# A GRU over 64 steps: the transpose of the new state moved from VectorE's block transpose and block moves to TensorE

## The chip, the cores and the metric

The kernel runs on one core of one Trainium2 chip. The metric is the device time of an execution in microseconds. Three runs of the kernel before gave a median of 1099.85 us (1099.21 to 1102.57).

## The reference

A GRU cell is scanned over 64 time steps for a batch of 128 rows with a state of 512 elements, in float32, and the input is added to every new state:

```python
def cell(h, x):
    gi = x @ W_ih + b_ih            # 512 -> 3 * 512
    gh = h @ W_hh + b_hh
    i_r, i_z, i_n = jnp.split(gi, 3, axis=-1)
    h_r, h_z, h_n = jnp.split(gh, 3, axis=-1)
    r = jax.nn.sigmoid(i_r + h_r)
    z = jax.nn.sigmoid(i_z + h_z)
    n = jnp.tanh(i_n + r * h_n)
    h_new = (1.0 - z) * n + z * h
    return (h_new, h_new)
...
x = x + swapaxes(scan(cell, cond_2048, swapaxes(x, 0, 1)))   # x: [128, 64, 512]
```

## The kernel before

**Tiles.** The batch is the partition dimension of the gates and of the state `h` (128 rows by 512 columns). A product with the weights needs the state turned round: `hT` holds the state with its 512 elements as four chunks of 128 partitions by 128 batch rows. The input comes from memory already turned, and the output is stored turned, so `hT` is also what the output is made of.

**Precision.** Each operand is split into a rounded part and a rest, both of type fp32r: `hT_hi` and `hT_lo`, `x_hi` and `x_lo`, and the weights once at the start. `products` (L210 to L215) makes one chunk's product in three matmuls of 128x128 by 128x512: hi by hi, hi by lo, lo by hi. A gate's product over four chunks is 12 matmuls, and a step has six such groups (three gates of the state, three of the input): 72 matmuls.

**The order on TensorE** is written out by hand (`step`, L243 to L260): the state products of this step in the order r, n, z, and then the input products of the next step in the order r, z, n. The input products don't need the new state; while they run, VectorE and ScalarE make it. The first state product of the next step waits for `hT_lo_ready` (L229). PSUM has two banks each for r and z and one each for the input's and the state's part of n, six of eight.

**The state's way in a step.** VectorE adds biases and combines (L409 to L433), ScalarE does sigmoid, tanh and sigmoid (L319 to L323). L433 writes `h`. Then `transpose_state` (L372): VectorE's transpose works in blocks of 32x32, so `hT_blocks` has each block turned but in its old place (L374), and 16 block moves put them into place, nine on VectorE (L382) and seven on ScalarE (L291). ScalarE rounds the two halves of `hT` (L296, `round_state`), VectorE makes the rests (L388, `split_state`), and adds the input to `hT` for the output (L441), which the SP queue stores (L187). The SP queue also loads the input four steps ahead (L167).

**The loops.** Each engine runs four steps, a loop of 14 turns of four steps, and four last steps. The last step of all (`last_step`, L443) makes its output from `h` itself and transposes nothing, so 63 steps transpose. At the start the SP queue loads weights, the first state in both forms (`hT` and `h[1]`) and the inputs of steps 1 to 3. Every engine waits on semaphores by hand; there is no planner.

Of the kernel before, what the change touches and what calls it, by code (L numbers as in the profile page):

```python
# [24 lines left out]

P = 128
UNROLL = 4
B = 32
VECTOR_MOVES = 9
GATE_R, GATE_Z, GATE_N = range(3)  # L30
STATE_ORDER = (GATE_R, GATE_N, GATE_Z)


def build(nc, x_t, x_last, cond, cond_t, w_ih, w_hh, b_ih, b_hh, out_t):
    f32 = mybir.dt.float32
    f32r = mybir.dt.float32r
    ALU = mybir.AluOpType
# [12 lines left out]
    with ExitStack() as ctx:  # L50
        def sb(name, shape, dt=f32):
            return ctx.enter_context(nc.sbuf_tensor(name, shape, dt))

        def bank(name):
            return ctx.enter_context(nc.psum_tensor(name, [P, D], f32))
# [18 lines left out]
        x_lo = [sb(f"x_lo{s}", [P, D], f32r) for s in range(2)]  # L74

        h = [sb(f"h{s}", [P, D]) for s in range(2)]
        hT_blocks = sb("hT_blocks", [P, D])
        hT = sb("hT", [P, D])
        hT_hi = sb("hT_hi", [P, D], f32r)
        hT_lo = sb("hT_lo", [P, D], f32r)  # L80

# [10 lines left out]
        ps_z = [bank(f"ps_z{s}") for s in range(2)]  # L92
        ps_in = bank("ps_in")
        ps_hn = bank("ps_hn")

# [34 lines left out]
        h_less_n_ready = sem("h_less_n_ready")  # L132
        z_part_ready = sem("z_part_ready")
        h_ready = sem("h_ready")
        blocks_ready = sem("blocks_ready")
        moved_by_vector = sem("moved_by_vector")
        moved_by_scalar = sem("moved_by_scalar")
        hT_hi_ready = [sem(f"hT_hi_ready{k}") for k in range(2)]
        hT_lo_ready = [sem(f"hT_lo_ready{k}") for k in range(2)]
        out_ready = sem("out_ready")  # L140
# [1 line left out]
        halves = [slice(0, HALF), slice(HALF, D)]  # L142
        w_raw, w_hi, w_lo = (wi_raw, wh_raw), (wi_hi, wh_hi), (wi_lo, wh_lo)


        moves = [(q, a) for q in range(P // B) for a in range(P // B)]

        def block_move(q, a):

            to = hT[a * B:(a + 1) * B, :].rearrange("p (c n) -> p c n", c=C)[:, :, q * B:(q + 1) * B]  # L150
            return to, hT_blocks[q * B:(q + 1) * B, :].rearrange("p (c n) -> p c n", c=C)[:, :, a * B:(a + 1) * B]

        def chunks_of(tensors, n):

# [9 lines left out]
        @block.sync  # L164
        def _(sp):
            def load_x(t, u):
                sp.dma_start(x_raw[u][:, :], x_t[bass.ds(t, 1), :, :].rearrange("a p n -> p (a n)")  # L167
                             ).then_inc(x_loaded[u], 16)

            def load_piece(n):  # L170
                hh, g, c0, c1 = pieces[n]
                rows = (w_ih, w_hh)[hh][c0 * P:c1 * P, g * D:(g + 1) * D]
                sp.dma_start(chunks_of(w_raw, n), rows.rearrange("(c p) n -> p c n", p=P)
                             ).then_inc(w_loaded[n], 16)

            for n in range(input_pieces):
                load_piece(n)
            sp.dma_start(hT[:, :], cond_t[:, :]).then_inc(cond_t_loaded, 16)
            for n in range(input_pieces, len(pieces)):
                load_piece(n)  # L180
            sp.dma_start(h[1][:, :], cond[:, :]).then_inc(cond_loaded, 16)
            for u in range(1, UNROLL):
                load_x(u, u)

            def step(t, u, more):
                sp.wait_ge(out_ready, t + 1)
                sp.dma_start(out_t[bass.ds(t, 1), :, :].rearrange("a p n -> p (a n)"), out_sb[u % 2][:, :]  # L187
                             ).then_inc(out_stored[u % 2], 16)
                if more:
                    load_x(t + UNROLL, u)  # L190

            for u in range(UNROLL):
                step(u, u, True)
            with sp.Fori(1, TURNS - 1) as turn:
                for u in range(UNROLL):
                    step(turn * UNROLL + u, u, True)
            for u in range(UNROLL - 1):
                step(LAST_BLOCK + u, u, False)
                if u == 0:
                    sp.dma_start(x_raw[0][:, :], x_last[:, :]).then_inc(x_last_loaded, 16)  # L200
            for k in range(2):
                sp.wait_ge(out_ready, T + k)
                sp.dma_start(out_t[T - 1, :, halves[k]], out_sb[1][:, halves[k]]).then_inc(out_stored[1], 16)
            sp.wait_ge(out_stored[0], 16 * (T // 2))
            sp.wait_ge(out_stored[1], 16 * (T // 2 + 1))
# [3 lines left out]
        def _(pe):  # L209
# [23 lines left out]
                return last  # L233


            pe.wait_ge(x_hi_ready, 1)
            pe.wait_ge(x_lo_ready, 1)
            input_products(GATE_R, ps_r[0], 0, True)
# [4 lines left out]
            def step(t, u, first_step=False, more=True):  # L243
                s, nxt = u % 2, (u + 1) % 2
                for g in STATE_ORDER:
                    if g == GATE_N and not first_step:
                        pe.wait_ge(ghn_ready, t)
                    out, ready = {GATE_R: (ps_r[s], r_sum_ready), GATE_Z: (ps_z[s], z_sum_ready),
                                  GATE_N: (ps_hn, hn_sum_ready)}[g]
                    state_products(g, out, t, first_step).then_inc(ready, 1)  # L250
                if more:
                    pe.wait_ge(x_hi_ready, t + 2)
                    pe.wait_ge(x_lo_ready, t + 2)
                    if not first_step:
                        pe.wait_ge(pre_r_ready, t)
                        pe.wait_ge(pre_z_ready, t)
                    input_products(GATE_R, ps_r[nxt], nxt, False)
                    input_products(GATE_Z, ps_z[nxt], nxt, False)
                    pe.wait_ge(gin_ready, t + 1)
                    input_products(GATE_N, ps_in, nxt, False).then_inc(in_sum_ready, 1)  # L260

# [10 lines left out]
        def _(act):  # L272
# [9 lines left out]
                act.wait_ge(x_loaded[v], block_start * (16 // UNROLL) + 16)  # L282
                nc.scalar.activation(x_hi[v % 2][:, :], x_raw[v][:, :], ACT.Copy).then_inc(x_hi_ready, 1)  # L283

            def move_blocks(t, first_step):
                act.wait_ge(blocks_ready, t + 1)
                if not first_step:
                    act.wait_ge(out_ready, t)
                for q, a in moves[VECTOR_MOVES:]:
                    to, what = block_move(q, a)  # L290
                    last = nc.scalar.activation(to, what, ACT.Copy)  # L291
                last.then_inc(moved_by_scalar, 1)

            def round_state():
                for k in range(2):
                    nc.scalar.activation(hT_hi[:, halves[k]], hT[:, halves[k]], ACT.Copy  # L296
                                         ).then_inc(hT_hi_ready[k], 1)

            def round_piece(n):
# [4 lines left out]
            for n in range(input_pieces):  # L304
                round_piece(n)
            act.wait_ge(cond_t_loaded, 16)
            round_state()
            for n in range(input_pieces, len(pieces)):
                round_piece(n)
            round_x(0, 1)  # L310

            def step(base, u, first_step=False, more_x=True):
                t = base + u
                if more_x:
                    act.wait_ge(in_sum_ready, t + 1)
# [5 lines left out]
                nc.scalar.activation(n_gate[:, :], n_gate[:, :], ACT.Tanh).then_inc(n_ready, 1)  # L321
                act.wait_ge(pre_z_ready, t + 1)
                nc.scalar.activation(z_gate, pre_z, ACT.Sigmoid).then_inc(z_ready, 1)  # L323
                move_blocks(t, first_step)
                act.wait_ge(moved_by_vector, t + 1)
                act.wait_ge(moved_by_scalar, t + 1)
                round_state()

            for u in range(UNROLL):
                step(0, u, first_step=u == 0)  # L330
            with act.Fori(1, TURNS - 1) as turn:
                for u in range(UNROLL):
                    step(turn * UNROLL, u)
# [32 lines left out]
        def _(dve):  # L366
# [2 lines left out]
                nc.vector.tensor_tensor(chunks_of(w_lo, n), chunks_of(w_raw, n), chunks_of(w_hi, n).bitcast(f32),  # L369
                                        ALU.subtract).then_inc(w_lo_ready, 1)  # L370

            def transpose_state(t, s, first_step):  # L372
                dve.wait_ge(h_ready, t + 1)
                nc.vector.transpose(hT_blocks[:, :], h[s][:, :]).then_inc(blocks_ready, 1)  # L374
                dve.wait_ge(blocks_ready, t + 1)
                if first_step:
                    dve.wait_ge(hT_lo_ready[1], 1)
                else:
                    dve.wait_ge(out_ready, t)
                for q, a in moves[:VECTOR_MOVES]:  # L380
                    to, what = block_move(q, a)
                    last = nc.vector.tensor_copy(to, what)  # L382
                last.then_inc(moved_by_vector, 1)

            def split_state(count):
                for k in range(2):
                    dve.wait_ge(hT_hi_ready[k], count)
                    nc.vector.tensor_tensor(hT_lo[:, halves[k]], hT[:, halves[k]],  # L388
                                            hT_hi[:, halves[k]].bitcast(f32), ALU.subtract
                                            ).then_inc(hT_lo_ready[k], 1)  # L390

            nc.vector.memset(table_probe[:, 0:1], 0.0).then_inc(probe_ready, 1)
            for n in range(input_pieces):
                split_piece(n)
            split_state(1)
            for n in range(input_pieces, len(pieces)):
                split_piece(n)
            dve.wait_ge(bias_ready, 1)
# [21 lines left out]
            def step(base, u, first_ring=False):  # L420
# [10 lines left out]
                tt(h_less_n[:, :], z_gate, h_less_n[:, :], mult).then_inc(z_part_ready, 1)  # L431
                dve.wait_ge(z_part_ready, t + 1)
                tt(h[s][:, :], n_gate[:, :], h_less_n[:, :], add).then_inc(h_ready, 1)  # L433
                transpose_state(t, s, first_ring and u == 0)
                split_state(t + 2)
                dve.wait_ge(moved_by_vector, t + 1)
                dve.wait_ge(moved_by_scalar, t + 1)

                if not (first_ring and u < 2):
                    dve.wait_ge(out_stored[s], base * 8 + u // 2 * 16)  # L440
                tt(out_sb[s][:, :], hT[:, :], x_raw[u][:, :], add).then_inc(out_ready, 1)  # L441

            def last_step():  # L443

# [59 lines left out]
```

## Time and profile before

| | |
|---|---|
| runs, median of 3 | 1099.85 us (1099.21 to 1102.57) |
| profiled execution: span, first to last instruction | 1097.2 us |
| median of the runs less that span | 2.65 us |
| TensorE, matmuls in flight | 1079.5 us (98%), 4608 matmuls |
| TensorE, weight loads | 867.8 us (79%), 4608 loads |
| VectorE | 665.8 us (61%) |
| ScalarE | 358.4 us (33%) |
| GpSimd | 89.7 us (8%) |
| mean granted TensorE clock | 0.997 |

Of the profiled execution only the span is recorded; its own time is taken as the span and the 2.65 us around it. PE is TensorE's matmul, PEld its weight load (which lies beside matmuls), DVE VectorE, ACT ScalarE, POOL GpSimd, SPq the queue of SyncE that issues DMAs. A matmul's record is longer than its share of the engine, since matmuls are pipelined: the pace is read from the distance between starts. L213 and the like are lines of the kernel.

### The profile page before, as it was taken

The page shows a single profiled execution, that of the slowest core. Times are in us where ns is not written, and L with a number is a line of the kernel's source. Part 1 is how long each engine was busy: PE and PEld are TensorE (multiplying, and loading weights), DVE is VectorE, ACT ScalarE, POOL GpSimd, SP SyncE. Part 2 cuts the span into 40 slices and gives each one's busy share as a digit, 9 for nine tenths or more (in the row PEclk, how much of TensorE's full clock was granted, in tenths as well). Part 3 has the DMA queues.
Part 4 walks back from the last instruction along what each step waited for, and adds up shares of the span by engine and source line. Part 5 has one row for each costly group of instructions (what it writes and reads, how often), then busy time and mean ns, then how long its engine had stood idle before and what let it go on. Part 6 is the DMA issues. An engine that isn't in the chain of part 4 may idle for free.

```text
span 1097.2 us, 12989 instructions
## 1 busy us (share of the span) xinstructions
PE 1079.5 (98%) x4608; PEld 867.8 (79%) x4608; DVE 665.8 (61%) x1419; ACT 358.4 (33%) x844; POOL 89.7 (8%) x71
## 2 busy tenths in 40 slices
PE   6999999999999999999999999999999999999997
PEld 5788888888888888888888888888888888888886
DVE  6656556566566565565665655655656656556565
ACT  6323233233232332332332323323323333233232
POOL 2200000000000000000000000000000000000000
PEclk9999999999999999999999999999999999999999
DMA  7010010110110101101101001011011010110100
GB/s 287 20 39 29 30 39 19 38 38 19 38 35 22 38 20 38 38 19 38 38 19 38 29 28 38 19 38 38 19 38 38 19 38 25 33 38 19 38 30 20
DMA packets 22352, 40.81 MB, mean 37 GB/s; under 512 B 2370, under 2 KB 2626, under 8 KB 22340
## 3 DMA queue, kind: packets, MB, share of 16 engines
q1 hardware_dynamic: 22192, 40.38, 10.9%
q10 hardware_dynamic: 148, 0.27, 0.1%
q8 instruction: 7, 0.11, 0.0%
q14 instruction: 5, 0.04, 0.0%
HBM read 23.87 MB, written 16.78 MB: 37 GB/s over the span
## 4 chain that ended last, share of the span: by engine, by line
PE 97%; issue 2%; POOL 1%; DMA 0%; DVE 0%; ACT 0%; DVEq 0%; POOLq 0%
PE ps_r L213 11%; PE ps_r L214 11%; PE ps_r L215 11%; PE ps_z L215 11%; PE ps_z L214 11%; PE ps_z L213 11%; PE ps_hn L215 5%; PE ps_in L215 5%; PE ps_in L214 5%; PE ps_hn L214 5%; PE ps_hn L213 5%; PE ps_in L213 5%; DMA x_raw<-x_t 0%; POOL bh L355 0%; POOL x_lo L349 0%
## 5 line engine op out<-in xcount | busy, mean ns | idle before, releaser
L291 ACT ACTIVATE hT<-hT_blocks 32x128 f32<-32x128 f32 x441 | 135.6, 307 | 149.4 <-DVE hT_blocks L374 144.9
L349 POOL TENSOR_TENSOR x_lo<-x_raw,x_hi 128x512 fp32r<-128x512 f32 x64 | 82.6, 1292 | 945.4 <-ACT x_hi L283 945.4
L382 DVE COPY hT<-hT_blocks 32x128 f32<-32x128 f32 x567 | 123.2, 217 | 8.9
L413 DVE TENSOR_TENSOR scratch<-ps_hn,bh 128x512 f32<-128x512 f32 x64 | 44.3, 692 | 132.8 <-PE ps_hn L215 132.8
L411 DVE TENSOR_TENSOR scratch<-ps_r,bi 128x512 f32<-128x512 f32 x64 | 44.3, 692 | 132.8 <-PE ps_r L215 132.8
L321 ACT ACTIVATE n_gate<-n_gate 128x512 f32<-128x512 f32 x63 | 39.9, 633 | 226.3 <-DVE n_gate L418 226.3
L213 PE MATMUL ps_r<-wi_hi,x_hi 128*128 128x512 f32 x256 | 102.8, 402 | 10.0 <-DVE wi_lo L369 7.5
L213 PE MATMUL ps_r<-wh_hi,hT_hi 128*128 128x512 f32 x256 | 101.4, 396 | 1.8 <-DVE wh_lo L369 1.8
L214 PE MATMUL ps_r<-wi_lo,x_hi 128*128 128x512 f32 x256 | 102.6, 401 | 0.0
L215 PE MATMUL ps_r<-wi_hi,x_lo 128*128 128x512 f32 x256 | 102.5, 400 | 0.0
L215 PE MATMUL ps_r<-wh_hi,hT_lo 128*128 128x512 f32 x256 | 101.3, 396 | 0.0
L215 PE MATMUL ps_in<-wi_hi,x_lo 128*128 128x512 f32 x256 | 101.2, 396 | 0.0
L215 PE MATMUL ps_z<-wh_hi,hT_lo 128*128 128x512 f32 x256 | 101.2, 396 | 0.0
L215 PE MATMUL ps_z<-wi_hi,x_lo 128*128 128x512 f32 x256 | 101.2, 396 | 0.0
L213 PE MATMUL ps_in<-wi_hi,x_hi 128*128 128x512 f32 x256 | 101.2, 396 | 0.0
L214 PE MATMUL ps_in<-wi_lo,x_hi 128*128 128x512 f32 x256 | 101.2, 396 | 0.0
L213 PE MATMUL ps_hn<-wh_hi,hT_hi 128*128 128x512 f32 x256 | 101.2, 396 | 0.0
L214 PE MATMUL ps_hn<-wh_lo,hT_hi 128*128 128x512 f32 x256 | 101.2, 396 | 0.0
L215 PE MATMUL ps_hn<-wh_hi,hT_lo 128*128 128x512 f32 x256 | 101.2, 396 | 0.0
L213 PE MATMUL ps_z<-wh_hi,hT_hi 128*128 128x512 f32 x256 | 101.2, 396 | 0.0
L214 PE MATMUL ps_z<-wh_lo,hT_hi 128*128 128x512 f32 x256 | 101.2, 396 | 0.0
L214 PE MATMUL ps_z<-wi_lo,x_hi 128*128 128x512 f32 x256 | 101.2, 395 | 0.0
(56 smaller groups left out, 1726.4 us busy)
## 6 DMA issues: line engine op xcount, KB each, us to landing
x_raw<-x_t SPq DMA_DIRECT2D x63, 256.0 KB, 2.7
out_t<-out_sb SPq DMA_DIRECT2D x63, 256.0 KB, 2.0
wi_raw<-w_ih SPq DMA_DIRECT2D x4, 512.0 KB, 7.7
wh_raw<-w_hh SPq DMA_DIRECT2D x4, 512.0 KB, 10.9
wi_raw<-w_ih SPq DMA_DIRECT2D x4, 256.0 KB, 4.3
wh_raw<-w_hh SPq DMA_DIRECT2D x4, 256.0 KB, 10.3
x_raw<-x_t ACTq DMA_DIRECT2D x1, 256.0 KB, 4.1
hT<-cond_t SPq DMA_DIRECT2D x1, 256.0 KB, 8.9
```

What stands on the lines that cost most here:

```text
L213: nc.tensor.matmul(out[:, :], a_hi[:, rows], w_hi[:, g, c, :], start=first, stop=False)
L214: nc.tensor.matmul(out[:, :], a_hi[:, rows], w_lo[:, g, c, :], start=False, stop=False)
L215: return nc.tensor.matmul(out[:, :], a_lo[:, rows], w_hi[:, g, c, :], start=False, stop=last)
L291: last = nc.scalar.activation(to, what, ACT.Copy)
L321: nc.scalar.activation(n_gate[:, :], n_gate[:, :], ACT.Tanh).then_inc(n_ready, 1)
L349: nc.gpsimd.tensor_tensor(x_lo[v % 2][:, :], x_raw[v][:, :], x_hi[v % 2][:, :].bitcast(f32), ALU.subtract).then_inc(x_lo_ready, 1)
L382: last = nc.vector.tensor_copy(to, what)
L411: tt(pre_r, ps_r[s][:, :], bi[:, columns(GATE_R)], add).then_inc(pre_r_ready, 1)
L413: tt(ghn, ps_hn[:, :], bh[:, columns(GATE_N)], add).then_inc(ghn_ready, 1)
```

## The change

The new state is transposed by four TensorE transposes of 128x128 into two PSUM banks, two transposes in each (`turn_state`). They stand between the z and the n input products of the step, after waits for the identity (first step) or for the output of the step before, and for `h`. VectorE's block transpose, `hT_blocks` and all sixteen block moves are gone. ScalarE's rounding, VectorE's rest and the output's add read the two PSUM banks in place of `hT`; the add is in two halves. `hT` in SBUF remains for the first state alone. The identity is a new input of 128x128, loaded by the SP queue between the first state and the inputs of steps 1 to 3. PSUM is then in use to its last bank.

```diff
+        identity = sb("identity", [P, P])
+        ps_hT = [bank(f"ps_hT{k}") for k in range(2)]
...
             sp.dma_start(h[1][:, :], cond[:, :]).then_inc(cond_loaded, 16)
+            sp.dma_start(identity[:, :], ident[:, :]).then_inc(identity_loaded, 16)
...
+            def turn_state(t, s, first_step):
+
+                if first_step:
+                    pe.wait_ge(identity_loaded, 16)
+                else:
+                    pe.wait_ge(out_ready, t)
+                pe.wait_ge(h_ready, t + 1)
+                for c in range(C):
+                    cols = slice(c * P, (c + 1) * P)
+                    here = slice(c % HC * P, (c % HC + 1) * P)
+                    last = nc.tensor.transpose(ps_hT[c // HC][:, here], h[s][:, cols], identity[:, :])
+                    if c % HC == HC - 1:
+                        last.then_inc(turned[c // HC], 1)
...
                     input_products(GATE_R, ps_r[nxt], nxt, False)
                     input_products(GATE_Z, ps_z[nxt], nxt, False)
+                    turn_state(t, s, first_step)
                     pe.wait_ge(gin_ready, t + 1)
                     input_products(GATE_N, ps_in, nxt, False).then_inc(in_sum_ready, 1)
...
-            def move_blocks(t, first_step):
-                act.wait_ge(blocks_ready, t + 1)
-                if not first_step:
-                    act.wait_ge(out_ready, t)
-                for q, a in moves[VECTOR_MOVES:]:
-                    to, what = block_move(q, a)
-                    last = nc.scalar.activation(to, what, ACT.Copy)
-                last.then_inc(moved_by_scalar, 1)
-
-            def round_state():
+            def round_state(src, count=None):
                 for k in range(2):
-                    nc.scalar.activation(hT_hi[:, halves[k]], hT[:, halves[k]], ACT.Copy
+                    if count is not None:
+                        act.wait_ge(turned[k], count)
+                    nc.scalar.activation(hT_hi[:, halves[k]], src[k], ACT.Copy
                                          ).then_inc(hT_hi_ready[k], 1)
...
-                move_blocks(t, first_step)
-                act.wait_ge(moved_by_vector, t + 1)
-                act.wait_ge(moved_by_scalar, t + 1)
-                round_state()
+                round_state([bank_[:, 0:HALF] for bank_ in ps_hT], t + 1)
...
-            def transpose_state(t, s, first_step):
-                dve.wait_ge(h_ready, t + 1)
-                nc.vector.transpose(hT_blocks[:, :], h[s][:, :]).then_inc(blocks_ready, 1)
-                dve.wait_ge(blocks_ready, t + 1)
-                if first_step:
-                    dve.wait_ge(hT_lo_ready[1], 1)
-                else:
-                    dve.wait_ge(out_ready, t)
-                for q, a in moves[:VECTOR_MOVES]:
-                    to, what = block_move(q, a)
-                    last = nc.vector.tensor_copy(to, what)
-                last.then_inc(moved_by_vector, 1)
...
-                    nc.vector.tensor_tensor(hT_lo[:, halves[k]], hT[:, halves[k]],
+                    nc.vector.tensor_tensor(hT_lo[:, halves[k]], src[k],
                                             hT_hi[:, halves[k]].bitcast(f32), ALU.subtract
                                             ).then_inc(hT_lo_ready[k], 1)
...
-                tt(out_sb[s][:, :], hT[:, :], x_raw[u][:, :], add).then_inc(out_ready, 1)
+                tt(out_sb[s][:, halves[0]], ps_hT[0][:, 0:HALF], x_raw[u][:, halves[0]], add)
+                tt(out_sb[s][:, halves[1]], ps_hT[1][:, 0:HALF], x_raw[u][:, halves[1]], add).then_inc(out_ready, 1)
```

## Rows read from the trace of the kernel before

**Rows 1.** The page: busy us, share of the span, instructions of each engine

```profile
PE 1079.5 (98%) x4608; PEld 867.8 (79%) x4608; DVE 665.8 (61%) x1419; ACT 358.4 (33%) x844; POOL 89.7 (8%) x71
```

**Rows 2.** The page: chain that ended last, shares of the span by engine

```profile
PE 97%; issue 2%; POOL 1%; DMA 0%; DVE 0%; ACT 0%; DVEq 0%; POOLq 0%
```

**Rows 3.** Groups by form: busy us, mean ns of one, idle before and its releasers

```profile
L291 ACT ACTIVATE hT<-hT_blocks 32x128 f32<-32x128 f32 x441 | 135.6, 307 | 149.4 <-DVE hT_blocks L374 144.9
L382 DVE COPY hT<-hT_blocks 32x128 f32<-32x128 f32 x567 | 123.2, 217 | 8.9
L213 PE MATMUL ps_r<-wi_hi,x_hi 128*128 128x512 f32 x256 | 102.8, 402 | 10.0 <-DVE wi_lo L369 7.5 <-POOL x_lo L349 2.5
...
L213 PE MATMUL ps_r<-wh_hi,hT_hi 128*128 128x512 f32 x256 | 101.4, 396 | 1.8 <-DVE wh_lo L369 1.8
...
L388 DVE TENSOR_TENSOR hT_lo<-hT,hT_hi 128x256 fp32r<-128x256 f32 x128 | 48.7, 422 | 44.3 <-ACT hT_hi L296 44.3
...
L374 DVE STREAM_TRANSPOSE hT_blocks<-h 128x512 f32<-128x512 f32 x63 | 44.8, 711 | 2.1
...
L441 DVE TENSOR_TENSOR out_sb<-hT,x_raw 128x512 f32<-128x512 f32 x63 | 43.1, 685 | 0.0
```

**Rows 4.** Windows, one step: us, busy of PE, PEld, DVE, ACT, POOL, clock, DMA

```profile
500.39:517.19 16.80, 16.80 (x73) 13.52 (x72) 10.16 (x22) 5.41 (x13) 1.30 (x1) 1.00 0.09 31
```

**Rows 5.** Timeline, the same step: start us, us, engine line, operation, [idle before]

```profile
505.57 0.69 DVE L433 TENSOR_TENSOR h<-n_gate,h_less_n 128x512 f32<-128x512 f32 x1
...
507.05 2.22 ACT L291 ACTIVATE hT<-hT_blocks 32x128 f32<-32x128 f32 x7 [2.30 <-DVE hT_blocks L374]
...
508.56 0.40 PE L215 MATMUL ps_z<-wi_hi,x_lo 128*128 128x512 f32 x1
508.56 0.19 PEld L213 LDWEIGHTS ps_in<-wi_hi,x_hi 128*128 128x128 f32 x1
508.79 0.40 PE L213 MATMUL ps_in<-wi_hi,x_hi 128*128 128x512 f32 x1
...
509.26 0.40 PE L215 MATMUL ps_in<-wi_hi,x_lo 128*128 128x512 f32 x1
...
509.36 0.73 ACT L296 ACTIVATE hT_hi<-hT 128x256 fp32r<-128x256 f32 x2
...
509.81 0.76 DVE L388 TENSOR_TENSOR hT_lo<-hT,hT_hi 128x256 fp32r<-128x256 f32 x2 [0.70 <-ACT hT_hi L296]
...
511.36 0.19 PEld L213 LDWEIGHTS ps_r<-wh_hi,hT_hi 128*128 128x128 f32 x1
```

**Rows 6.** Timeline, TensorE restarting after an idle stretch at the start

```profile
18.82 0.19 PEld L213 LDWEIGHTS ps_r<-wh_hi,hT_hi 128*128 128x128 f32 x1 [1.26 <-issue]
18.85 0.47 PE L213 MATMUL ps_r<-wh_hi,hT_hi 128*128 128x512 f32 x1 [0.85 <-DVE wh_lo L369]
18.93 0.19 PEld L214 LDWEIGHTS ps_r<-wh_lo,hT_hi 128*128 128x128 f32 x1
19.16 0.39 PE L214 MATMUL ps_r<-wh_lo,hT_hi 128*128 128x512 f32 x1
...
19.39 0.40 PE L215 MATMUL ps_r<-wh_hi,hT_lo 128*128 128x512 f32 x1
```

**Rows 7.** Timeline, the first step's input products and its new state

```profile
31.17 0.47 PE L213 MATMUL ps_r<-wi_hi,x_hi 128*128 128x512 f32 x1 [2.49 <-POOL x_lo L349]
...
33.12 0.63 PE L213 MATMUL ps_r<-wi_hi,x_hi 128*128 128x512 f32 x1
...
34.82 0.63 PE L214 MATMUL ps_r<-wi_lo,x_hi 128*128 128x512 f32 x1
...
35.71 0.69 DVE L433 TENSOR_TENSOR h<-n_gate,h_less_n 128x512 f32<-128x512 f32 x1
```

**Rows 8.** Timeline at the start: the loads of x, and their rounding

```profile
13.48 1.90 SPq L167 DMA_DIRECT2D x_raw<-x_t  x3
...
23.27 1.34 ACT L283 ACTIVATE x_hi<-x_raw 128x512 fp32r<-128x512 f32 x2 [0.72 <-DMA x_raw<-x_t]
```

More of the change, by code:

```diff
@@ L27, with build @@
 UNROLL = 4
-B = 32
-VECTOR_MOVES = 9
 GATE_R, GATE_Z, GATE_N = range(3)
 STATE_ORDER = (GATE_R, GATE_N, GATE_Z)
-def build(nc, x_t, x_last, cond, cond_t, w_ih, w_hh, b_ih, b_hh, out_t):
+def build(nc, x_t, x_last, cond, cond_t, w_ih, w_hh, b_ih, b_hh, ident, out_t):
     f32 = mybir.dt.float32
@@ L76, in build @@
         h = [sb(f"h{s}", [P, D]) for s in range(2)]
-        hT_blocks = sb("hT_blocks", [P, D])
         hT = sb("hT", [P, D])
+        identity = sb("identity", [P, P])
         hT_hi = sb("hT_hi", [P, D], f32r)
@@ L134, in build @@
         h_ready = sem("h_ready")
-        blocks_ready = sem("blocks_ready")
-        moved_by_vector = sem("moved_by_vector")
-        moved_by_scalar = sem("moved_by_scalar")
+        identity_loaded = sem("identity_loaded")
+        turned = [sem(f"turned{k}") for k in range(2)]
         hT_hi_ready = [sem(f"hT_hi_ready{k}") for k in range(2)]
@@ L143, in build @@
         w_raw, w_hi, w_lo = (wi_raw, wh_raw), (wi_hi, wh_hi), (wi_lo, wh_lo)
[L146 to L151, printed above, removed]
         def chunks_of(tensors, n):
@@ L306, in _ @@
             act.wait_ge(cond_t_loaded, 16)
-            round_state()
+            round_state([hT[:, cols] for cols in halves])
             for n in range(input_pieces, len(pieces)):
@@ L310, in _, with step @@
             round_x(0, 1)
-            def step(base, u, first_step=False, more_x=True):
+            def step(base, u, more_x=True):
                 t = base + u
@@ L323, in step @@
                 nc.scalar.activation(z_gate, pre_z, ACT.Sigmoid).then_inc(z_ready, 1)
-                move_blocks(t, first_step)
-                act.wait_ge(moved_by_vector, t + 1)
-                act.wait_ge(moved_by_scalar, t + 1)
-                round_state()
+                round_state([bank_[:, 0:HALF] for bank_ in ps_hT], t + 1)
             for u in range(UNROLL):
-                step(0, u, first_step=u == 0)
+                step(0, u)
             with act.Fori(1, TURNS - 1) as turn:
@@ L370, in split_piece, with split_state @@
                                         ALU.subtract).then_inc(w_lo_ready, 1)
-            def transpose_state(t, s, first_step):
-                dve.wait_ge(h_ready, t + 1)
-                nc.vector.transpose(hT_blocks[:, :], h[s][:, :]).then_inc(blocks_ready, 1)
-                dve.wait_ge(blocks_ready, t + 1)
-                if first_step:
-                    dve.wait_ge(hT_lo_ready[1], 1)
-                else:
-                    dve.wait_ge(out_ready, t)
-                for q, a in moves[:VECTOR_MOVES]:
-                    to, what = block_move(q, a)
-                    last = nc.vector.tensor_copy(to, what)
-                last.then_inc(moved_by_vector, 1)
-            def split_state(count):
+            def split_state(src, count):
                 for k in range(2):
                     dve.wait_ge(hT_hi_ready[k], count)
-                    nc.vector.tensor_tensor(hT_lo[:, halves[k]], hT[:, halves[k]],
+                    nc.vector.tensor_tensor(hT_lo[:, halves[k]], src[k],
                                             hT_hi[:, halves[k]].bitcast(f32), ALU.subtract
@@ L394, in _ @@
                 split_piece(n)
-            split_state(1)
+            split_state([hT[:, cols] for cols in halves], 1)
             for n in range(input_pieces, len(pieces)):
@@ L433, in step @@
                 tt(h[s][:, :], n_gate[:, :], h_less_n[:, :], add).then_inc(h_ready, 1)
[L434 to L437, printed above, removed]
+                split_state([bank_[:, 0:HALF] for bank_ in ps_hT], t + 2)
                 if not (first_ring and u < 2):
                     dve.wait_ge(out_stored[s], base * 8 + u // 2 * 16)
-                tt(out_sb[s][:, :], hT[:, :], x_raw[u][:, :], add).then_inc(out_ready, 1)
+                tt(out_sb[s][:, halves[0]], ps_hT[0][:, 0:HALF], x_raw[u][:, halves[0]], add)
+                tt(out_sb[s][:, halves[1]], ps_hT[1][:, 0:HALF], x_raw[u][:, halves[1]], add).then_inc(out_ready, 1)
             def last_step():
@@ L494 @@
         "b_hh": np.ascontiguousarray(inputs["L0_cond_b_hh"]),
+        "ident": np.eye(P, dtype=np.float32),
     }
```

## The prediction

> **What bounds the kernel now.** I read the busy shares first. TensorE has a matmul in flight for 1079.5 us of a span of 1097.2 us, VectorE is busy for 61% and ScalarE for 33% [rows 1]. A share of busy time is not yet a bound, so the chain of waits comes next: of the work that ended last, 97% of the span is TensorE and 2% issue, and VectorE and ScalarE have 0% [rows 2]. Third come the groups of instructions with the idle time ahead of them. The reader should look at the last column: TensorE stood idle for 10.0 us ahead of the first input products and 1.8 us ahead of the first state products, all at the start, while weights were still being split [rows 3]. Every other group of matmuls has 0.0 there. So inside the 63 repeated steps TensorE never waits for the state.
>
> Last I read one step in order of time. From the first z product of one step to that of the next it is 16.80 us, with the granted clock at 1.00 (2.4 GHz) [rows 4]. A step has 72 matmuls (six groups of 12), so one costs 16.80 / 72 = 0.2333 us. The whole: 64 x 72 = 4608 matmuls x 0.2333 = 1075.2 us, and the rest of the span is the start and the tail.
>
> The state's way lies beside this. In that step h is written at 505.57 + 0.69 = 506.26. VectorE transposes it, both engines move blocks, ScalarE rounds two halves (509.36 to 510.09) and VectorE subtracts (509.81 to 510.57). TensorE needs the result at its first state product, whose weights load at 511.36 [rows 5]. The state is ready 0.8 us early. That is the slack that the removed work had; making it larger gives nothing.
>
> **The change, part by part.**
>
> *Removed from VectorE and ScalarE.* Each of 63 steps loses a block transpose (711 ns), nine copies of 217 ns and seven of 307 ns [rows 3]. VectorE drops 0.71 + 1.95 = 2.66 us a step, ScalarE 2.15 us. The chain has 0% of both, so I cost it at 0.
>
> *Output in two halves.* One add of 685 ns [rows 3] becomes two of 256 columns. By the 422 ns of the subtraction of that size that is 0.84 us, 0.16 us more, on an engine that then has 2.5 us a step more idle time. Cost 0. With the cover gone it would be 10 us.
>
> *Added to TensorE.* Four transposes a step in 63 steps (the last step makes none): 252 weight loads of 128x128 and 252 streams of 128 columns. They stand in TensorE's own order, between the z input products and the n input products, and nothing on TensorE runs beside them. All of their pace is on the path. The trace has no transpose and no matmul of 128 columns, so I bound the pace.
>
> From below: a stream of 512 columns takes 0.2333, a quarter is 0.058 us. Then 252 x 0.058 = 14.7 us. A gain below that is excluded as far as the transposes themselves go, since they replace nothing on TensorE.
>
> What a load costs when no long stream hides it can be read where TensorE restarts after an idle stretch. The load starts at 18.82 and the next load at 18.93; the first matmul's record starts at 18.85 and the next at 19.16, which is 0.31, that is 0.08 more than the usual 0.23 [rows 6]. In the steady stream a load starts just as the matmul before it starts (both at 508.56 [rows 5]). Put together: a load needs about 0.11 us until its matmul can go, and then the next load can go. A stream of 128 columns (0.058) is shorter than that, so a run of transposes is paced by loads at 0.11 us. The first transpose's load hides behind the last z product; the three others and the first n load do not, so the step grows by 4 x 0.11 = 0.44 us, and the run by 252 x 0.11 = 27.7 us.
>
> From above: a transpose takes the whole slot of a matmul, 0.2333 us, because it or the change of mode in and out of it has a fixed cost that a stream of 512 columns covers. 252 x 0.2333 = 58.8 us. I take 0.11, the row nearest to what is issued, and keep 0.058 and 0.2333 for the range.
>
> Here a rule of the Trainium skill speaks against the change. Its page "TensorE: Matmul & The Clock Gate", section "Part 4: PE-mode transpose", says that a 128x128 bf16 transpose took about 390 ns alone and about 275 ns within a kernel, most of it the latency of reading SBUF. By that the sum would be an estimate of 252 x 0.275 = 69.3 us. The trace shows that a record's length is not its pace: matmuls of 396 ns [rows 3] start every 0.233 us. The same page, section "Back-to-back issue gap", has load and matmul pairs of 128 columns at about 81 ns each, an estimate of 20.4 us. I keep 27.7, between the two.
>
> *The waits.* Three are added ahead of the transposes: the identity (once), out_ready of the step before, and h_ready of this step. Behind them on TensorE stand the n input products and with them all later steps. In the step shown the first transpose would load its weights at 508.56, and h is there at 506.26: 2.3 us early [rows 5]. The output of the step before is some 14 us old. In the first step h is written at 35.71 + 0.69 = 36.40, and the r products start at 31.17 [rows 7]: the 24 products ahead of the transposes take 5.6 us even at 0.2333, to 36.8. So every added wait costs 0. If h were late, each 0.1 us would cost 6.3 us over 63 steps.
>
> *What is late next.* After the last transpose starts (508.79 + 0.33 = 509.12), its record, by the 0.18 us that a 396 ns record has beyond its columns, ends near 509.4. The first half was done 0.2 earlier: rounding some 0.4 (two halves from 509.36 to 510.09), subtraction 0.42, the second half's subtraction right behind it, all ready near 510.5. TensorE wants it at 511.36 + 0.44 = 511.80. Slack 1.3 us, more than before. With 0.2333 a transpose both move together. The output adds end near 511.3, before the n products end at 511.76 + 0.44 = 512.2.
>
> *The wait of the n products on gin_ready* stands behind the transposes instead of before them; gin is the first thing that VectorE makes in a step, long before. Cost 0.
>
> *The SP queue at the start* gets one load of 64 KB between h and x_raw 1 to 3. Those three issue in 1.90 us, 0.63 each, and x_hi of the next x runs at 23.27, while TensorE resumes only at 31.17, when POOL has made x_lo [rows 7, 8]. Some 0.6 us later is hidden by 6 us. Cost 0.
>
> *The sum.* The profiled span is 1097.2; the median of the runs is 1099.85, so 2.65 us lie around the span. 1097.2 + 27.7 = 1124.9 for the span, and 1099.85 + 27.7 = 1127.6 for the run; I round to 1128.
>
> **Rivals.**
>
> *Transposes at a quarter slot.* The next load runs wholly under the stream before it, because the 0.11 holds latency that a queue of loads overlaps. For: loads' records overlap already at 18.82 and 18.93. Against: one background load at a time is all that the stream shows. 1099.85 + 14.7 = 1114.5.
>
> *Transposes at a whole slot or a drain at each change of mode.* Full fp32 data against the rounded kind of all other matmuls is a new form in this program, and no row shows how the two follow each other. 1099.85 + 58.8 = 1158.7. By the load's record of 0.19 us alone [rows 6] it is 252 x 0.19 = 47.9, that is 1147.7.
>
> *Full fp32 costs several passes.* Four passes of load and stream at 0.11 are 0.44 us a transpose, 110.9 us in all: 1210.7. A transpose has only one use for each element, and the instruction asks for a transpose, not a product, so I hold this for unlikely.
>
> *The clock falls.* At 33.12 to 34.82 four matmuls take 1.70 us, 0.425 each (1.2 GHz), after TensorE had been idle for 2.49 us ahead of 31.17 [rows 7]. If 0.44 us of short streams did the same in every step, some 10 matmuls would pay 0.19 more: 1.9 x 63 = 120 us on top of 27.7, 1247. Against: the transposes leave no idle stretch, and the idle stretch of 0.85 us ahead of 18.85 left the pace at 0.23 (19.16 to 19.39 [rows 6]). The skill's same section, Part 4, says that the full clock does not engage for transposes; that is this rival, and no row can test it.
>
> *Not slower.* At the low clock a matmul takes 0.425, half of it is 0.2125; at the full clock it takes 0.2333. If the 0.021 between is lost to VectorE and ScalarE reading SBUF, the removed block moves give part of it back. The place is every matmul; it decides from 27.7 / 4608 = 6 ns a matmul on. All of it back would be 4608 x 0.021 = 97, so 1099.85 + 27.7 - 97 = 1031. Against: matmuls while both engines move blocks (507.05 to 509.27) are no further apart than the next ones: three from 508.56 to 509.26 take 0.70, and 19.16 to 19.39 took 0.23 with no block move at all [rows 5, 6].
>
> **How the numbers follow.** Chances: 0.48 load-paced (1128, own range 1122 to 1134), 0.14 a quarter slot (1114.5), 0.22 a slot or something under it (1148 to 1159), 0.08 several passes (1211), 0.04 clock (1247), 0.04 not slower. The range takes the first three, 0.84: 1113 to 1161. A change within 0.3% (3.3 us), which is about what this measurement can't tell from none, lies only in the last case: faster 0.02, same 0.02, slower 0.96.
>
> **What would show it.** In the changed profile the transposes are a TensorE group x252. Right is: starts 0.11 apart, first n product 0.67 after the last z product's start instead of 0.23, a step of 17.24 us instead of 16.80, with the pace of 512-column matmuls still 0.2333 and no idle time ahead of transposes or of the first state product. VectorE falls to about 666 - 63 x 2.5 = 508 us and ScalarE to 358 - 136 = 222 us, both without effect. A wait of TensorE on h, on hT_lo or on the output would show the cover wrong; a granted clock under 1.00 in the steps would show the clock's case; a pace under 0.2273 the last one. The prediction is wrong if starts are more than 0.19 or less than 0.06 apart.

## The result, and the profile after

The changed kernel takes 1128.15 us (median of 4 runs, 1123.55 to 1128.65), the kernel before 1099.53 us beside it (4 runs, 1098.95 to 1102.57). The ratio is 1.0253, with a 95% interval of 1.0228 to 1.0277: slower by 28.6 us. The profiled execution has a span of 1126.7 us and an own time of 1128.65 us, so 1.95 us lie around it, where the prediction took 2.65.

The page of the changed kernel, busy shares and the chain by engine; they answer to [rows 1, 2]:

```profile
PE 1107.2 (98%) x4860; PEld 892.9 (79%) x4860; DVE 501.3 (44%) x852; ACT 218.4 (19%) x403; POOL 90.3 (8%) x71
...
PE 97%; issue 2%; POOL 1%; DMA 0%; DVE 0%; ACT 0%; DVEq 0%; POOLq 0%
```

VectorE lost 164 us of work and ScalarE 140 us, and the chain is still 97% TensorE. TensorE has 252 matmuls more. Its groups in the changed kernel (busy us, mean ns of one, idle before), with the transposes, which only this kernel has:

```profile
L238 PE MATMUL ps_hT<-identity,h 128*128 128x128 f32 x252 | 37.7, 272 | 0.0
L238 PEld LDWEIGHTS ps_hT<-identity,h 128*128 128x128 f32 x252 | 31.4, 140 | 8.7
```

The last figure of the first row is the one to look at: no idle time stands ahead of the transposes. The 8.7 us of the second row are pauses of the weight load, 0.14 us a step, while matmuls stream beside it; TensorE does not stand still in them. One step in order of time, answering to [rows 5]; the state `h` is written first:

```profile
502.90 0.69 DVE L417 TENSOR_TENSOR h<-n_gate,h_less_n 128x512 f32<-128x512 f32 x1
...
505.88 0.40 PE L207 MATMUL ps_z<-wi_hi,x_lo 128*128 128x512 f32 x1
505.88 0.59 PEld L238 LDWEIGHTS ps_hT<-identity,h 128*128 128x128 f32 x4
506.12 0.60 PE L238 MATMUL ps_hT<-identity,h 128*128 128x128 f32 x4
506.44 0.19 PEld L205 LDWEIGHTS ps_in<-wi_hi,x_hi 128*128 128x128 f32 x1
506.47 0.48 PE L205 MATMUL ps_in<-wi_hi,x_hi 128*128 128x512 f32 x1
506.53 0.66 ACT L296 ACTIVATE hT_hi<-ps_hT 128x256 fp32r<-128x256 f32 x2 [4.46 <-PE ps_hT L238]
506.55 0.19 PEld L206 LDWEIGHTS ps_in<-wi_lo,x_hi 128*128 128x128 f32 x1
506.78 0.39 PE L206 MATMUL ps_in<-wi_lo,x_hi 128*128 128x512 f32 x1
...
506.95 0.76 DVE L372 TENSOR_TENSOR hT_lo<-ps_hT,hT_hi 128x256 fp32r<-128x256 f32 x2 [3.35 <-ACT hT_hi L296]
...
509.11 0.19 PEld L205 LDWEIGHTS ps_r<-wh_hi,hT_hi 128*128 128x128 f32 x1
```

The reader should see three things. `h` is ready at 503.59, and the first transpose's weights load at 505.88, 2.3 us later, so no wait was added. `hT_lo` (two halves, 506.95 + 0.76) is ready at 507.71, and the state products' weights load at 509.11: 1.4 us of slack where there were 0.8. And from the last z product to the second n product it is 0.90 us (505.88 to 506.78), where two plain slots of 0.2333 would be 0.47: the step grew by 0.43.

Where the 29.5 us between the two spans lie can be read from four rows. First the kernel before, then the changed one: the first step's row right behind its z input products, and the last z product of the run.

```profile
38.39 0.40 PE L213 MATMUL ps_in<-wi_hi,x_hi 128*128 128x512 f32 x1
...
1090.95 0.40 PE L215 MATMUL ps_z<-wh_hi,hT_lo 128*128 128x512 f32 x1
```

```profile
40.99 0.60 PE L238 MATMUL ps_hT<-identity,h 128*128 128x128 f32 x4
...
1120.44 0.40 PE L207 MATMUL ps_z<-wh_hi,hT_lo 128*128 128x512 f32 x1
```

The last row is 29.49 us later. Of these, 2.60 us were lost before any transpose had run (40.99 against 38.39). The 63 steps of transposes took the other 26.89 us, 0.427 a step or 0.107 a transpose.

### The profile page after: what moved, and what is told of

Same layout as the page of the kernel before. It is cut to its first block, busy times and chain, and to the rows that moved or that the text cites. A ratio compares the mean times of both kernels' runs of the same rounds, so it can differ in the third digit from the quotient of the medians.

```text
span 1126.7 us, 12298 instructions
## 1 busy us (share of the span) xinstructions
PE 1107.2 (98%) x4860; PEld 892.9 (79%) x4860; DVE 501.3 (44%) x852; ACT 218.4 (19%) x403; POOL 90.3 (8%) x71
## 4 chain that ended last, share of the span: by engine, by line
PE 97%; issue 2%; POOL 1%; DMA 0%; DVE 0%; ACT 0%; DVEq 0%; POOLq 0%
PE ps_r L205 11%; PE ps_r L206 11%; PE ps_r L207 11%; PE ps_z L205 10%; PE ps_z L207 10%; PE ps_z L206 10%; PE ps_in L205 5%; PE ps_hn L207 5%; PE ps_hn L206 5%; PE ps_hn L205 5%; PE ps_in L207 5%; PE ps_in L206 5%; PE ps_hT L238 2%; DMA x_raw<-x_t 0%; POOL bh L352 0%
## 5 line engine op out<-in xcount | busy, mean ns | idle before, releaser
L372 DVE TENSOR_TENSOR hT_lo<-ps_hT,hT_hi 128x256 fp32r<-128x256 f32 x126 | 47.6, 420 | 211.6 <-ACT hT_hi L296 211.6
L205 PE MATMUL ps_in<-wi_hi,x_hi 128*128 128x512 f32 x256 | 106.5, 416 | 0.0
L205 PE MATMUL ps_z<-wi_hi,x_hi 128*128 128x512 f32 x256 | 101.4, 396 | 0.0
L206 PE MATMUL ps_r<-wh_lo,hT_hi 128*128 128x512 f32 x256 | 101.2, 395 | 0.0
```

Source lines behind the costliest of these rows:

```text
L205: nc.tensor.matmul(out[:, :], a_hi[:, rows], w_hi[:, g, c, :], start=first, stop=False)
L206: nc.tensor.matmul(out[:, :], a_hi[:, rows], w_lo[:, g, c, :], start=False, stop=False)
L372: nc.vector.tensor_tensor(hT_lo[:, halves[k]], src[k], hT_hi[:, halves[k]].bitcast(f32), ALU.subtract).then_inc(hT_lo_ready[k], 1)
```

## The experiments

Ten kernels were run, each beside the kernel before on the same chip (its medians there: 1098.35, 1099.69 and 1097.98 us). Since the start differs by some microseconds from run to run (last part below), the step's length is the sharper number: the distance between the first z state product of two steps that follow each other. It is 16.80 before [rows 4] and 17.23 in the changed kernel:

```profile
497.71 0.40 PE L205 MATMUL ps_z<-wh_hi,hT_hi 128*128 128x512 f32 x1
...
514.94 0.40 PE L205 MATMUL ps_z<-wh_hi,hT_hi 128*128 128x512 f32 x1
```

**No transposes.** In `turn_state`, and in ScalarE's wait:

```diff
+                if not first_step:
+                    return
...
-                        act.wait_ge(turned[k], count)
+                        act.wait_ge(turned[k], 1)
+                        if k == 0:
+                            act.wait_ge(h_ready, count)
```

> The changed kernel with its four transposes in the first step only; in later steps rounding and output read the first step's transposed state again, so the recurrence is left out. Everything else of the change stays: no block transpose, no block moves, the identity's load, the waits. Theory (the transposes' pace on TensorE is all of the loss, what left VectorE and ScalarE is worth nothing): 1099.5 plus one step's 0.4, within 0.3% of the kernel before, 1097 to 1103. Rival (the removed moves gave TensorE something back and the transposes cost more than they seem): clearly under 1096. Rival (part of the 29 us comes from something else in the change, a wait, the reads of PSUM or the start): over 1103.

Measured: 1097.52 us (12 runs), ratio to the kernel before 0.9991, interval 0.9981 to 1.0002. This kernel leaves the recurrence out and keeps the rest. Without the transposes the whole of the change is worth nothing that can be measured, neither way: some thousand operations fewer on VectorE and ScalarE (2263 before, 1255 here) give TensorE nothing, and the waits, the identity's load and the reads of PSUM cost nothing. Two rows of its trace, one step apart, are 16.79 us apart:

```profile
502.36 0.40 PE L205 MATMUL ps_z<-wh_hi,hT_hi 128*128 128x512 f32 x1
...
519.15 0.40 PE L205 MATMUL ps_z<-wh_hi,hT_hi 128*128 128x512 f32 x1
```

**Both ways.** The kernel before with its block moves, and between the z and n products:

```diff
+                    pe.wait_ge(h_ready, t + 1)
+                    for c in range(C):
...
+                        nc.tensor.transpose(ps_hT[c // HC][:, here], h[s][:, cols], identity[:, :])
```

> The kernel before, with its block transpose and moves kept and used, and with the same four transposes a step into two spare PSUM banks that nobody reads, at the same place after the same wait for h, and the identity's load. Theory: the same time as the changed kernel, 1126 to 1129, with TensorE's starts unchanged at 0.11 us. Rival (the relief of the two engines matters): slower than the changed kernel by more than 3 us.

Measured: 1127.79 us (4 runs), ratio 1.0268 (1.0248 to 1.0288), the changed kernel's time with VectorE at 665.7 us busy instead of 501.3. Its step is 17.23 us (496.72 to 513.95 and 17.22 to the next). The two runs together settle the sign: the loss in the steps is the four transposes in TensorE's order and nothing else.

**Twice the transposes, and the same four spread out.**

```diff
+                    nc.tensor.transpose(ps_hT[c // HC][:, here], h[s][:, cols], identity[:, :])
                     last = nc.tensor.transpose(ps_hT[c // HC][:, here], h[s][:, cols], identity[:, :])
```

> The changed kernel with each transpose made twice in a row into the same place, eight a step, 504 in all. Theory (a run of transposes is paced by its weight loads at 0.11 us): 0.43 us more a step, 27 us more than the changed kernel, 1153 to 1157. Rival (two changes of mode a step, in and out of the transposes, at about 0.10 each, and 0.058 for a stream of 128 columns): the second four cost 0.23 a step, 14.7 us more, 1141 to 1144.

```diff
-                    turn_state(t, s, first_step)
+                    turn = turn_state(t, s, first_step)
                     pe.wait_ge(gin_ready, t + 1)
-                    input_products(GATE_N, ps_in, nxt, False).then_inc(in_sum_ready, 1)
+                    input_products(GATE_N, ps_in, nxt, False, turn).then_inc(in_sum_ready, 1)
```

Here `turn_state` only waits and gives back a function, `turn(c)`, which makes one transpose and is called ahead of chunk c.

> The changed kernel with one transpose ahead of each of the four chunks of the n input products (three matmuls each), in place of four in a row ahead of them all. Theory (the load after each transpose is the one that no long stream hides): each transpose still costs 0.11 us, the same 1126 to 1129, and no wait, since the second half of the state still has some 2 us. Rival (changes of mode at 0.10 each): eight changes a step in place of two, 0.6 us a step more, 38 us more, about 1166.

Measured: doubled, 1153.88 us (4 runs, 1151.37 to 1156.38), a step of 17.66 us (505.10 to 522.76), 0.43 more than with four. The median lies in the bounds of the theory, 1153 to 1157, two runs below them. Spread: 1125.27 us (4 runs, 1122.85 to 1130.49), somewhat under the expected 1126 to 1129, a step of 17.21 us (510.04 to 527.25). The runs of both kernels scatter by 5 us and more, through the start (last part), so the steps decide; the doubled kernel's first, then the spread one's:

```profile
505.10 0.40 PE L205 MATMUL ps_z<-wh_hi,hT_hi 128*128 128x512 f32 x1
...
522.76 0.40 PE L205 MATMUL ps_z<-wh_hi,hT_hi 128*128 128x512 f32 x1
```

```profile
510.04 0.40 PE L205 MATMUL ps_z<-wh_hi,hT_hi 128*128 128x512 f32 x1
...
527.25 0.40 PE L205 MATMUL ps_z<-wh_hi,hT_hi 128*128 128x512 f32 x1
```

The rival's 1141 to 1144 and 1166 are both out. Next to each other a transpose costs 0.107, each between two long matmuls 0.41 / 4 = 0.102, so nothing is paid for changing between transposes and products. The first step of the doubled kernel shows single starts, 0.11 apart:

```profile
36.50 0.27 PE L238 MATMUL ps_hT<-identity,h 128*128 128x128 f32 x1
36.61 0.27 PE L239 MATMUL ps_hT<-identity,h 128*128 128x128 f32 x1
36.71 0.27 PE L238 MATMUL ps_hT<-identity,h 128*128 128x128 f32 x1
36.82 0.27 PE L239 MATMUL ps_hT<-identity,h 128*128 128x128 f32 x1
```

In the spread kernel a chunk of three n products with its transpose takes 0.80 us instead of 0.70:

```profile
36.65 0.27 PE L241 MATMUL ps_hT<-identity,h 128*128 128x128 f32 x1
36.68 0.47 PE L205 MATMUL ps_in<-wi_hi,x_hi 128*128 128x512 f32 x1
36.99 0.39 PE L206 MATMUL ps_in<-wi_lo,x_hi 128*128 128x512 f32 x1
37.22 0.39 PE L207 MATMUL ps_in<-wi_hi,x_lo 128*128 128x512 f32 x1
37.45 0.27 PE L241 MATMUL ps_hT<-identity,h 128*128 128x128 f32 x1
```

**What the 0.107 is.** So far a transpose costs as much as the prediction gave a weight load, but a stream of 128 columns of full fp32 could have that price too. Four runs put four ordinary fp32r matmuls in the transposes' place in the kernel before, M columns of weights and N of stream (M and N stand for the numbers in each kernel):

```diff
+                    for c in range(C):
+                        nc.tensor.matmul(ps_hT[c // HC][0:M, 0:N], x_hi[nxt][:, c * P:c * P + M],
+                                         wi_hi[:, GATE_Z, c, 0:N], start=True, stop=True)
```

> The kernel before with four more ordinary fp32r matmuls a step between the z and the n input products: weights of 128 columns, a stream of 128 columns, into spare PSUM banks that nobody reads. No transpose, no other type, no wait. Theory (pace of the weight load, 0.11 us whatever the kind): step of 17.23 us, 0.43 more than 16.80, starts 0.11 apart. Rival (0.11 is the price of a transpose or of full fp32): less than 0.11, near the 0.058 of a quarter slot, step of 17.03.

> As the run with 128 columns, the stream cut to 64 columns, the weights still 128 columns. Theory (pace of the load): the same step of 17.23 us. Rival (a fixed part of 0.055 and the stream at full clock, 0.027): 0.08 each, step of 17.13 us. Rival (the stream alone): 0.029 each, step of 16.92.

> As the run with 128 columns, the stream of 256 columns. Theory (the longer of load, 0.11, and stream, 0.107 to 0.117): step of 17.23 to 17.27 us. Rival (fixed part and stream add up, 0.055 and 0.107): 0.16 each, step of 17.45 us.

> As the run with a stream of 64 columns, and the weights cut to 64 columns too. Theory (pace of the load, which goes with the weights' columns): clearly less than with 128 weight columns, between 0.055 and 0.085 each, step of 17.02 to 17.14 us; the first load of the n products still costs its 0.11. Rival (a fixed price per pair of load and matmul): the same step of 17.23 us.

Measured, the first z state product of two steps for each: M 128 and N 128, then N 64, then N 256, then M 64 and N 64.

```profile
511.77 0.40 PE L214 MATMUL ps_z<-wh_hi,hT_hi 128*128 128x512 f32 x1
...
529.00 0.40 PE L214 MATMUL ps_z<-wh_hi,hT_hi 128*128 128x512 f32 x1
```

```profile
514.28 0.40 PE L214 MATMUL ps_z<-wh_hi,hT_hi 128*128 128x512 f32 x1
...
531.52 0.40 PE L214 MATMUL ps_z<-wh_hi,hT_hi 128*128 128x512 f32 x1
```

```profile
512.68 0.40 PE L214 MATMUL ps_z<-wh_hi,hT_hi 128*128 128x512 f32 x1
...
529.95 0.40 PE L214 MATMUL ps_z<-wh_hi,hT_hi 128*128 128x512 f32 x1
```

```profile
510.44 0.40 PE L214 MATMUL ps_z<-wh_hi,hT_hi 128*128 128x512 f32 x1
...
527.51 0.40 PE L214 MATMUL ps_z<-wh_hi,hT_hi 128*128 128x512 f32 x1
```

| weights x stream | step, us | over 16.80 | run, us |
|---|---|---|---|
| 128 x 128, transpose | 17.23 | 0.43 | 1128.15 |
| 128 x 128 | 17.23 | 0.43 | 1125.53 (2 runs) |
| 128 x 64 | 17.24 | 0.44 | 1128.65 (1 run) |
| 128 x 256 | 17.27 | 0.47 | 1128.09 (1 run) |
| 64 x 64 | 17.07 | 0.27 | 1118.94 (1 run) |

The last column holds the start too: TensorE idles 4.03 us at the start of the 128 x 64 profile and 0.62 us at that of 128 x 256, so only the steps are compared. Half the stream changes nothing; twice the stream costs 0.47 / 4 = 0.117, which is the stream's own half slot; half the weights' columns bring the step down by 0.17. All rivals of these four runs are out. In these widths a pair of load and matmul costs the longer of its stream and the load that follows it. For the last row of the table that says three following loads of 64 columns and the n products' first load of 128: 0.27 - 0.107 = 0.163, 0.054 each. The loads of a middle step show the same split. Two 64-column loads that lie two loads apart start 0.11 apart, and so do the n products' first load of 128 and the one behind it:

```profile
501.76 0.13 PEld L261 LDWEIGHTS ps_hT<-wi_hi,x_hi 128*64 128x64 f32 x1
...
501.87 0.14 PEld L261 LDWEIGHTS ps_hT<-wi_hi,x_hi 128*64 128x64 f32 x1
501.93 0.19 PEld L214 LDWEIGHTS ps_in<-wi_hi,x_hi 128*128 128x128 f32 x1
502.04 0.19 PEld L215 LDWEIGHTS ps_in<-wi_lo,x_hi 128*128 128x128 f32 x1
```

**The start.** The 2.60 us at the start had still no reason. GpSimd's `x_lo`, the second input's rest, in the kernel before; then the same in the changed kernel with TensorE's wait for it, answering to [rows 7]:

```profile
29.77 2.52 POOL L349 TENSOR_TENSOR x_lo<-x_raw,x_hi 128x512 fp32r<-128x512 f32 x2
```

```profile
31.34 2.49 POOL L346 TENSOR_TENSOR x_lo<-x_raw,x_hi 128x512 fp32r<-128x512 f32 x2
32.74 0.76 PE L205 MATMUL ps_r<-wi_hi,x_hi 128*128 128x512 f32 x1 [3.92 <-POOL x_lo L346]
```

Two windows, 28 to 36 and 36 to 42 us (columns as in [rows 4]); the kernel before first, then the changed one:

```profile
28.00:36.00 8.00, 5.51 (x17) 4.05 (x17) 5.80 (x9) 1.86 (x3) 4.29 (x3) 0.79 0.01 2
36.00:42.00 6.00, 6.00 (x27) 4.82 (x27) 5.05 (x15) 3.48 (x10) 0.00 (x0) 1.00 0.00 0
```

```profile
28.00:36.00 8.00, 4.08 (x12) 2.94 (x11) 4.30 (x7) 1.48 (x3) 4.79 (x3) 0.72 0.00 0
36.00:42.00 6.00, 6.00 (x25) 4.79 (x24) 2.05 (x4) 0.97 (x3) 0.00 (x0) 0.80 0.01 3
```

The last numbers but two are the granted clock. GpSimd's x_lo came later (31.34 against 29.77), TensorE idled 3.92 us instead of 2.49 and went on 1.57 us later (32.74 against 31.17). The clock then stayed at its low level (1.2 GHz) for longer, 12 matmuls of 0.43 us pace in a row where the kernel before has 7, and that makes up the other 1.03 of the 2.60. The last two runs move this work off GpSimd, in both kernels: VectorE makes that rest and the sum of the two biases, right behind the last weight split.

```diff
-            nc.gpsimd.tensor_tensor(bi[:, 0:2 * D], bi[:, 0:2 * D], bh[:, 0:2 * D], ALU.add).then_inc(bias_ready, 1)
-            for v in range(1, UNROLL):
+            pool.wait_ge(x_lo_ready, 2)
+            for v in range(2, UNROLL):
...
+            dve.wait_ge(in_sum_ready, 1)
+            dve.wait_ge(x_hi_ready, 2)
+            nc.vector.tensor_tensor(x_lo[1][:, :], x_raw[1][:, :], x_hi[1][:, :].bitcast(f32),
+                                    ALU.subtract).then_inc(x_lo_ready, 1)
+            dve.wait_ge(bias_spread, 2)
+            nc.vector.tensor_tensor(bi[:, 0:2 * D], bi[:, 0:2 * D], bh[:, 0:2 * D], ALU.add).then_inc(bias_ready, 1)
             dve.wait_ge(bias_ready, 1)
```

> The kernel before with two small works of the start moved from GpSimd to VectorE, behind the last weight split: the rest of the second input (x_lo 1) and the sum of the two biases. In the profile of before TensorE waits 2.49 us for x_lo and then runs some nine matmuls at the low clock. Theory (what the profiled pair differs by beyond the transposes is this start, not the change): TensorE goes on at once at 28.9, VectorE's chain of the first step then ends near 38.9 and TensorE waits for it some 2 us; 1.5 to 3 us less than the kernel before, and runs that lie closer together. Rival (the start is hidden or the later wait eats it all): within 1 us of the kernel before.

> The changed kernel with the same two works moved at the start. Theory: its state comes 2.5 us sooner after h in the first step, so TensorE waits only some 0.5 us for h; 1120 to 1124, and the distance to the kernel before with the same edit is then the transposes' 27 us less some 1 us of the shorter chain, 25 to 27. Rival (the start and the transposes have nothing to do with each other and the start is worth nothing): 1126 to 1128.

Measured: the kernel before with this start takes 1096.49 us (12 runs, all from 1096.06 to 1097.07), ratio 0.998 (0.9971 to 0.999), beside 17 runs of the kernel before from 1097.36 to 1101.89. That is 0.2% less than the kernel before. The median is 1.49 us less, a hair under the expected 1.5 to 3, and the runs lie together as expected. TensorE goes on at 28.88 without a wait, as expected. The wait that takes over was expected at 2 us and is 0.74:

```profile
38.18 0.50 PE L213 MATMUL ps_r<-wh_hi,hT_hi 128*128 128x512 f32 x1 [0.74 <-DVE hT_lo L388]
```

The changed kernel with this start takes 1122.27 us (5 runs, 1121.88 to 1123.77), within the expected 1120 to 1124. The distance between the two is 25.8 us, expected 25 to 27; the wait of 0.74 for `hT_lo` is only in the kernel with the block moves. TensorE's wait for `h` in the first step was expected at some 0.5 us and is 0.1: the transposes start at 34.25, 0.33 behind the last z product (33.92) instead of 0.23.

## Why the prediction was right, and what of it was not

*TensorE's pace is the bound and what leaves VectorE and ScalarE is worth nothing.* Right, and shown by the run without transposes (0.9991) and by the one with both ways.

*252 transposes at 0.11 us.* The reading of [rows 6] was right in kind and close in size: 0.107 measured, 26.9 us over the run where 27.7 had been forecast. It was the deciding step, since the bounds reached from 14.7 to 58.8. The term is 3% too large, as a transpose costs 0.107 and not 0.11. That the pace is the load's was then an inference from two rows; the runs with other widths show it. The rule of the Trainium skill that stood against it, page "TensorE: Matmul & The Clock Gate", section "Part 4: PE-mode transpose", has 275 ns within a kernel, for bf16. The record here, of full fp32, is 272 ns, so the trace agrees for the length of a record; the pace beside it is 0.107 us. Here the length of a record is no price in a stream. The prediction's other estimate of that kind, 20.4 us, was too low.

*The waits.* Each was costed at 0 with its slack. Measured slack ahead of the first transpose 2.3 us (forecast 2.3), ahead of the state products 1.4 (forecast 1.3). In the run with the early start the first step's transposes do start 0.1 us late: there the cover is gone once.

*First n product 0.67 after the last z product's start.* Its record starts 0.59 after (506.47) and is longer than the usual 0.40, 0.48. The next load starts at 506.55, which is the 0.67. The point was right; the mark given for it was the wrong one to look at.

*VectorE at 508 and ScalarE at 222 us.* They are at 501.3 and 218.4. The subtraction (420 ns a half) and the output's adds (415) are about as long as forecast, but in the step shown the second add's record starts 0.08 us before the first one's ends, and busy time counts that once; over 63 steps it is most of the 6.7 us between 508 and 501.3. ScalarE's rounding out of PSUM takes 381 ns a half where it took 411 from SBUF.

*Start costed at 0.* Of the profiled pair, 2.6 us lie at the start. The prediction also put all 10.0 us of idle time in [rows 3] down to weights being split; 2.5 of them are this wait for `x_lo`, the part that varies. The forecast of 1128 met 1128.15 with 0.8 us too much for the transposes and nothing for the start. That it met within 0.2 us is luck: the fastest run of the changed kernel took 1123.55.

Is the long start the change's? The identity's load took 0.62 us of the SP queue as forecast, but x_hi was ready long before GpSimd. The doubled and the spread kernel, which have the same start as the changed one, had the short one: GpSimd at 29.4 and 29.6, and no matmul at the low clock behind the wait. And two profiles of kernels that have neither transposes nor the identity, those with 128 x 64 and 64 x 64, had the long one: `x_lo` at 31.15 and 30.97, and TensorE idle for 4.03 and 3.74 us. So the start is long or short with or without the change. That it also makes the kernel before range over 4.5 us is likely, since with the work moved off GpSimd 12 runs lie within 1.0 us; but only one execution of each kernel has a profile, so no two starts of one kernel are shown side by side. Three of the four runs of the changed kernel lie near 1128. The kernel without transposes has the whole start of the changed one, first step's transposes included, and 2 of its 12 runs lie over 1100 (one of them is the profiled one, with TensorE idle for 4.06 us), where the kernel before has 3 of 17 and 5 of 17. That speaks against a start that the change makes long more often, but the runs are too few to close it.

*The other cases.* A quarter slot a transpose, a drain at each change, several passes, and a fall of the clock within the steps are all out: the granted clock in the changed kernel's steps is 1.00, and the pace of long matmuls is 0.2333 with or without the block moves, which also closes the case on the other side. The transposes are 0.43 of 17.23 us in a step, between long matmuls; what the clock does in a long stretch of transposes alone no run here shows.

## What to carry to other kernels

Where TensorE runs without a gap, as here, a transpose on it is not free, however idle it makes VectorE and ScalarE: first look whether anything waits for the work that is to be moved. Its price in this stream is not its record's length (0.272 us) but the pace of its weight load (0.107 us), and the load's pace can be read where the engine restarts after an idle stretch, as the distance from that load to the next. If a short matmul must go into such a stream, its columns of weights count, not its stream, as long as the stream is shorter than a load: with 128 columns of weights that held for streams of 64 and 128 columns, and at 256 the stream was just the longer.

## What the runs showed of the hardware

- A load of 128 columns and a matmul of 64 or of 128 columns cost the same 0.107 to 0.11 us in a stream; with 256 columns 0.117. A load of 64 columns comes to 0.054 from the step, and 0.055 between the starts of loads.
- Transposes of full fp32 have the pace of fp32r products of the same shape (step of 17.23 us both), though their load's record is shorter: 140 ns against 187 to 190.
- Ahead of the second input's first product TensorE was idle for 2.49 us (before), 3.92 (changed), 4.06 (no transposes), 3.80 (both ways), 4.03 (128 x 64) and 3.74 (64 x 64), and each time its clock then fell to 1.2 GHz for a few microseconds. After 2.10 us, in the spread kernel, it did not, and in the two kernels with the early start, without that idle stretch, it did not either. Ahead of the state products near 20.5 us the same followed an idle stretch of 2.61 us (doubled), 2.92 (128 x 128) and 2.41 (128 x 256), and did not follow one of 1.87 (the kernel before with the early start).
- Reading the transposed state out of PSUM, ScalarE rounds 128x256 in 381 ns; out of SBUF it took 411 ns.
